# Rows plus heads' sums computed in the last five edge blocks, with a new order of the front and of the blocks

### What is the reference?

```python
xn = _layernorm(x)
z = xn @ W.T
logits = z[src] @ a_src + z[dst] @ a_dst + e_feat @ a_e
alpha = softmax of leaky_relu(logits, 0.2) over the edges of each dst
gnn = segment_sum(alpha[:, None] * z[src], dst)
k, v = _ln(qkv, kln_w, kln_b), _ln(qkv, vln_w, vln_b)   # qkv: xn in 8 heads of 32
kv = einsum('bhnd,bhne->bhde', k, v) / N
mix = einsum('bhnd,bhde->bhne', qkv, kv) + xn
x = x + gnn + mix
x = x + _layernorm(x + moe(...)) # top-2 of 16 experts on _layernorm(x)
```

### What was edited?

The front turns and scores its tiles with four buffers in place of two and a lag of two tiles, and its loads are issued in another order. In the edge blocks the first takes five batches of heads and the next eight one each; the attribute matmuls stand behind all lookups; the last batch's products stand behind the first half of the softmax. The matrix KV is complete early in the tenth block, and in the last five blocks 25 pairs of tiles of x + xn x KV are computed between the lookups and stored as `y0`. The node update loads `y0` and adds only the sums times W; its normalization goes from VectorE to ScalarE.

```diff
--- before.py
+++ after.py
...
+    s.y0 = nc.dram_tensor("rows_without_neighbours", (NP, D), F32, kind="Internal").ap()
...
+        DEEP = 4
+        LATE = 2
+        xnT = sb("n_xnT", [P, DEEP, DC, P], F32)
         lines = sb("n_lines", [PAD, 2, P], F32)
-        pT = [ps(f"n_pT{j}", [P, DC, P]) for j in range(2)]
+        pT = [ps(f"n_pT{j}", [P, DC, P]) for j in range(DEEP)]
         pS = [ps(f"n_pS{j}", [PAD, P]) for j in range(2)]
-        pC = [ps(f"n_pC{j}", [P, PAD]) for j in range(2)]
+        pC = ps("n_pC", [P, PAD])
...
-            for i in range(2, TURNS, 2):
+            for i in range(2, TURNS):
...
+            sp.dma_start(s.srcT[:, :], s.src_cols).then_inc(cols_in, 16)
+            sp.dma_start(s.dst_c[:, :], s.dst_cols).then_inc(cols_in, 16)
+            sp.dma_start(s.dst_by.rearrange("(p e) a -> p (e a)", p=P), s.dst[0:EP].rearrange("(p e) -> p e", p=P)).then_inc(copied, 16)
...
                 act.wait_ge(xnT_done, k + 1)
-                if k >= 2:
-                    act.wait_ge(score_done, k - 1)
-                act.activation(xnT[:, k % 2, :, :], pT[k % 2][:, :, :], ACT.Identity).then_inc(by_act, 1)
+                if k >= DEEP:
+                    act.wait_ge(score_done, k - DEEP + 1)
+                act.activation(xnT[:, k % DEEP, :, :], pT[k % DEEP][:, :, :], ACT.Identity).then_inc(by_act, 1)
...
+            for k in range(NT):
                 turn(k)
-                score(k - 1)
-                if k % G == 3 and k >= G:
+                if k >= LATE + 1:
+                    score(k - LATE - 1)
+                if k % G == 6 and k >= G:
                     to_column(k // G - 1)
-            score(NT - 1)
+            for k in range(NT - LATE - 1, NT):
...
-        heads_of = [tuple(range(3))] + [(b + 2,) for b in range(1, len(batches) - 2)]
-        heads_of += [()] * (NB - len(heads_of))
-        HEADS_END = len(batches) - 2
+        FIRST_HEADS = 5
+        HEADS_END = len(batches) - FIRST_HEADS + 1
+        heads_of = [tuple(range(FIRST_HEADS))] + [(b + FIRST_HEADS - 1,) for b in range(1, HEADS_END)] + [()] * (NB - HEADS_END)
+        pairs_of = [range(i, min(i + 2, NT)) for i in range(0, NT, 2)]
+        MIXES = -(-len(pairs_of) // (NB - HEADS_END))
+        mixes_of = [range(max(0, b - HEADS_END) * MIXES, min(max(0, b + 1 - HEADS_END) * MIXES, len(pairs_of))) for b in range(NB)]
+        assert MIXES <= PER - 2
...
+            rows_of = lambda a, i: a[pairs_of[i][0] * P:(pairs_of[i][-1] + 1) * P, 0:D].rearrange("(q p) d -> p q d", p=P)
+            half = lambda a, i: a[:, i % 2 * 2:i % 2 * 2 + len(pairs_of[i]), :]
+
+            def load_mix(i):
+                sp.dma_start(half(hx, i), rows_of(s.xn, i)).then_inc(y_in[i % 2], 16)
+                sp.dma_start(half(dev, i), rows_of(s.x, i)).then_inc(y_in[i % 2], 16)
...
+                if b == HEADS_END:
+                    sp.wait_ge(kv_done, 1)
+                    load_mix(0)
+                    load_mix(1)
+                for i in mixes_of[b]:
+                    sp.wait_ge(y_added, i + 1)
+                    sp.dma_start(rows_of(s.y0, i), half(y, i)).then_inc(y_out[i % 2], 16)
+                    if i + 2 < len(pairs_of):
+                        load_mix(i + 2)
...
+            def mix_copy(i):
+                n = len(pairs_of[i])
+                dve.wait_ge(y_turned, i + 1)
+                dve.tensor_copy(turned[:, 1, 0:n, :], pTurned[1][:, 0:n, :]).then_inc(y_by_dve, 1)
+
+            def mix_add(i):
+
+                n, at = len(pairs_of[i]), i % 2 * 2
+                dve.wait_ge(y_done, i + 1)
+                if i >= 2:
+                    dve.wait_ge(y_out[i % 2], 16 * (i // 2))
+                dve.tensor_tensor(y[:, at:at + n, :], pMix[i % 2][:, 0:n, :], dev[:, at:at + n, :], ALU.add).then_inc(y_added, 1)
...
                 segments(b, B.R)
-                for c in range(b * PER, (b + 1) * PER):
-                    lookup(c)
+                if b == HEADS_END:
+                    products_of_heads()
+                    dve.sem_inc(kv_done, 1)
+                mixes = mixes_of[b]
+                for k in range(PER):
+                    lookup(b * PER + k)
+                    if 1 <= k <= len(mixes):
+                        mix_copy(mixes[k - 1])
+                    if 2 <= k <= len(mixes) + 1:
+                        mix_add(mixes[k - 2])
                 for i in heads_of[b]:
                     heads_a(i, len(batches[i]))
                     heads_b(i, len(batches[i]))
                     heads_c(i, len(batches[i]))
-                if b == HEADS_END:
-                    products_of_heads()
                 softmax(b, B.R)
                 consume(b, B)
...
+            def mix_copy(i):
+                n = len(pairs_of[i])
+                act.wait_ge(y_turned, i + 1)
+                act.activation(turned[:, 0, 0:n, :], pTurned[0][:, 0:n, :], ACT.Identity).then_inc(y_by_act, 1)
...
+                    mixes = mixes_of[b + 1]
                     for k in range(PER):
                         build(c + k)
+                        if 2 <= k <= len(mixes) + 1:
+                            mix_copy(mixes[k - 2])
...
+            def products(i):
+                pe.wait_ge(nh_ready, i + 1)
+                for q in range(len(batches[i])):
+                    for c in range(DC):
+                        last = pe.matmul(pG[:, c, :], nh[:, q, c, 0:P], nh[:, q, c, :], start=(i == 0 and q == 0 and c == 0), stop=(i == len(batches) - 1 and c == DC - 1))
+                last.then_inc(gram_done, 1)
+
+            def mix_turn(i):
+                pe.wait_ge(y_in[i % 2], 32 * (i // 2) + 32)
+                for q in range(len(pairs_of[i])):
+                    for c in range(DC):
+                        last = pe.transpose(pTurned[c][:, q, :], hx[:, i % 2 * 2 + q, c * P:(c + 1) * P], s.ident[:, :])
+                last.then_inc(y_turned, 1)
+
+            def mix_sum(i):
+                pe.wait_ge(y_by_act, i + 1)
+                pe.wait_ge(y_by_dve, i + 1)
+                if i >= 2:
+                    pe.wait_ge(y_added, i - 1)
+                for q in range(len(pairs_of[i])):
+                    for c in range(DC):
+                        last = pe.matmul(pMix[i % 2][:, q, c * P:(c + 1) * P], turned[:, c, q, :], s.KV[:, c, :], start=True, stop=True)
+                last.then_inc(y_done, 1)
...
-                c = b * PER
-                for k in range(c, c + 2):
-                    look(k)
+                if b == HEADS_END:
+                    pe.wait_ge(diag_ready, DC)
+                    for c in range(DC):
+                        last = pe.matmul(pG[:, c, 0:P], ones[:, :], diag[:, c, :], start=True, stop=True)
+                    last.then_inc(bc_done, 1)
+                mixes = mixes_of[b]
+                for k in range(PER):
+                    look(b * PER + k)
+                    if 2 <= k <= len(mixes) + 1:
+                        mix_sum(mixes[k - 2])
+                    if 1 <= k <= len(mixes):
+                        mix_turn(mixes[k - 1])
                 pe.wait_ge(keys_read, b + 1)
                 pe.wait_ge(attr_in, 16 * b + 16)
                 for m in range(R // 2):
                     at = RM - 2 - 2 * m
                     last = pe.matmul(pScore(0, R), s.apad[:, at:at + R], attr[:, m, :], start=(m == 0), stop=False)
                 last.then_inc(attr_done, 1)
-                for k in range(c + 2, (b + 1) * PER):
-                    look(k)
-                for i in heads_of[b]:
-                    pe.wait_ge(nh_ready, i + 1)
-                    for q in range(len(batches[i])):
-                        for c in range(DC):
-                            last = pe.matmul(pG[:, c, :], nh[:, q, c, 0:P], nh[:, q, c, :], start=(i == 0 and q == 0 and c == 0), stop=(i == len(batches) - 1 and c == DC - 1))
-                    last.then_inc(gram_done, 1)
-                if b == HEADS_END:
-                    pe.wait_ge(diag_ready, DC)
-                    for c in range(DC):
-                        last = pe.matmul(pG[:, c, 0:P], ones[:, :], diag[:, c, :], start=True, stop=True)
-                    last.then_inc(bc_done, 1)
+                for i in heads_of[b][:-1]:
+                    products(i)
                 pe.wait_ge(ssrc_ready, b + 1)
                 pe.wait_ge(looked, (B.t0 + R) // TC)
                 pe.matmul(pScore(0, R), ssrc[:, 0:R], s.ident[:, :], start=False, stop=True)
@@ -1124,6 +1203,9 @@
                     line_of(R, of[0:R, 0:1], of[0:R, P:W1]).then_inc(ends_done, 1)
                     pe.wait_ge(tot1_ready, 2 * b + k + 1)
                     spread(R).then_inc(wide_done, 1)
+                    if k == 0:
+                        for i in heads_of[b][-1:]:
+                            products(i)
...
+        x_t = tiled(s.y0)
...
-            def norms(i):
+            def factors(i):
                 dve.wait_ge(std_ready, i + 1)
-                link(dve.reciprocal(rstd[:, :], std[:, i % 2, :]))
```

(187 more changed lines are left out.)

6 lines of the change are left out of this document (removed).

### What did one profiled run look like?

One profiled execution on the slowest core, in us unless ns is written; L12 is line 12 of the kernel. 1 busy time (PEld: TensorE's weight loads), 2 busy tenths in 40 slices (PEclk: granted clock), 3 DMA queues, 4 the chain that ended last, 5 costly groups with the idle time before them and its releaser, 6 DMA issues. The chain is left out here.

```text
span 1955.7 us, 35079 instructions
## 1 busy us (share of the span) xinstructions
PE 1343.9 (69%) x10997; PEld 1216.8 (62%) x10997; DVE 1032.5 (53%) x3568; ACT 591.8 (30%) x1125; POOL 962.4 (49%) x1001
## 2 busy tenths in 40 slices
PE   5545574664764855746746857784599989989685
PEld 3244573663764745736745746774499988979574
DVE  5546666676666765666776664664122222232166
ACT  4351323213214223232222201221244434434341
POOL 0277776767777667667777710556222222222100
PEclk9756786886876867868868869776799999999897
DMA  7555645546456455454555404479222232242372
GB/s 225 189 158 169 177 128 165 158 131 187 115 163 187 117 161 174 120 156 137 163 174 171 127 20 121 152 214 265 85 68 67 70 101 84 84 146 65 109 232 95
DMA packets 164611, 275.20 MB, mean 141 GB/s; under 512 B 35266, under 2 KB 113838, under 8 KB 162542
## 3 DMA queue, kind: packets, MB, share of 16 engines
q0 software_dynamic: 47552, 130.73, 23.5%
q1 hardware_dynamic: 89548, 101.55, 16.6%
q10 hardware_dynamic: 27378, 41.25, 6.7%
HBM read 230.68 MB, written 43.16 MB: 140 GB/s over the span
## 5 line engine op out<-in xcount | busy, mean ns | idle before, releaser
L778 POOL DMA_INDIRECT rows<-xn_rows,srcT x784 | 759.1, 968 | 370.9 <-issue 235.3
L1142 PE MATMUL g_pA<-g_place,rows 128*128 128x128 f32 x3136 | 383.1, 289 | 46.2 <-DVE g_place L985 46.2
L1142 PEld LDWEIGHTS g_pA<-g_place,rows 128*128 128x128 f32 x3136 | 380.4, 205 | 49.9 <-DVE g_place L985 49.9
L1569 POOL DMA_INDIRECT results<-x_res,x_place x108 | 106.0, 982 | 343.3 <-DVE x_res L1632 343.3
L1030 ACT ACTIVATE g_onehot<-g_low,g_one 128x1024 bf16<-128x1024 bf16 x98 | 112.5, 1148 | 481.3 <-PE g_pR L1077 478.9
L1554 ACT ACTIVATE x_hid<-x_pH,b_sb 128x128 f32<-128x128 f32 x432 | 158.1, 368 | 241.9 <-PE x_pH L1593 217.2
L985 DVE TENSOR_SCALAR g_place<-g_ramp,relT,g_alphaS 128x128 f32<-128x128 f32 x784 | 217.3, 356 | 10.9 <-DVE g_basew L970 8.3
L1593 PEld LDWEIGHTS x_pH<-x_xT,w_sb 128*128 128x128 f32 x1728 | 211.3, 194 | 13.8 <-issue 7.8
L1599 PE MATMUL x_pY<-w_sb,x_hid 128*128 128x256 f32 x864 | 214.9, 392 | 7.0 <-DVE x_res L1632 7.0
L1593 PE MATMUL x_pH<-x_xT,w_sb 128*128 128x128 f32 x1728 | 214.3, 278 | 3.1 <-issue 1.4
L1599 PEld LDWEIGHTS x_pY<-w_sb,x_hid 128*128 128x128 f32 x864 | 157.7, 192 | 30.8 <-issue 7.7
(11 more groups left out here) (291 smaller groups left out, 1655.6 us busy)
## 6 DMA issues: line engine op xcount, KB each, us to landing
g_attr<-in_attr_turned SPq DMA_DIRECT2D x14, 1792.0 KB, 9.0
g_low<-low_digits ACTq DMA_DIRECT2D x98, 256.0 KB
x_rows<-rows_by_expert SPq DMA_DIRECT2D x109, 129.0 KB, 2.0
rows<-xn_rows,srcT POOLq DMA_INDIRECT x784, 3.1
f_res<-results SPq DMA_DIRECT2D x13, 896.0 KB
w_sb<-in_w ACTq DMA_DIRECT2D x18, 512.0 KB, 4.8
w_sb<-in_w SPq DMA_DIRECT2D x14, 512.0 KB, 11.9
xn_rows<-rows SPq DMA_DIRECT2D x7, 903.0 KB, 4.8
```

Of the source, the lines that this page charges most:

```text
L778: pool.indirect_dma_start(s.rows[:, t % RING, :], None, s.xn, bass.IndirectOffsetOnAxis(ap=s.srcT[:, t:t + 1], axis=0)).then_inc(ring[t % ...
L1142: last = pe.matmul(sums_of(n)[:, c, :], s.rows[:, (t + m) % RING, c * P:(c + 1) * P], place[:, n % 4 * WT_TILES + m, :], start=(m == 0 and ...
L1569: pool.indirect_dma_start(s.results, bass.IndirectOffsetOnAxis(ap=place[:, 0:1], axis=0), res[:, :], None).then_inc(res_out, 16)
```

### How fast was the old version?

| what | value |
| --- | --- |
| time, median of 3 runs | 1960.07 us (1958.43 to 1964.17) |
| the profiled execution, its own time | 1957.56 us |
| its span in the profile | 1955.7 us |
| TensorE busy (matmul) | 1343.9 us, 69% |
| VectorE busy | 1032.5 us, 53% |
| GpSimd busy | 962.4 us, 49% |
| ScalarE busy | 591.8 us, 30% |
| mean granted TensorE clock | 0.812 |
| first gather | 83.75 us |
| last gather | 1131.0 us |
| last window of `agg` added | 1182 us |
| first and last scatter of rows to experts | 1226.9 and 1375.2 us |

### What happened to the run time?

New time over old: 1.022, so slower.

The changed kernel takes 2003.47 us (median of 4, 2000.23 to 2010.21) against 1960.95 us before: ratio 1.022, 95% interval 1.019 to 1.0251, so it is slower by 1.9 to 2.5%. The two traces split the difference by where a stage ends. The exponential of a block's softmax on ScalarE, one a block, serves as the clock of the edge stage.

The account below looks back on a forecast made before the run. The edge stage, 84 to 1184 us, was taken to set the time, by the VectorE and TensorE chain or gathers. Terms -48 - 19 - 7 + 6 + 60 = -8 us gave 1952 us, range 1922 to 1988.

Parts of the forecast that it names:

- the price of a bare pair: Last five edge blocks: three of five pairs wait for landings, near 6.5 us each against 2.8; +60 us with start.
- The attribute matmuls: Last five edge blocks: they now stand bare behind the pairs, within the 12 us a block, without their own figure.
- The blocks with heads: Eight edge blocks: head products leave the path, attribute matmuls run beside heads; 6 us each, to gather pace, -48 us.
- The node update: After the edge stage: KV product, transposes and VectorE's normalization go, the loop stays; only about 19 us gained.
- The front: Start of the kernel: deeper buffers gain 7 us.
- The first block: First edge block: two more batches of heads cost 6 us.
- The strongest other side: Late blocks: gathers and one-hots share the DMA engines, bare pairs take 8 us, 23 us more; kernel ends at 1975 us.

### Why was the forecast wrong?

The forecast was a gain of 8 us (1952 us, with 1922 to 1988 us as its range); the kernel became 42.5 us slower, 2003.47 against 1960.95 us.

**Main cause.** In the last five edge blocks each pair of rows is loaded only once the pair two before it is added, and that addition stands behind the copy of the pair between, which itself waits for a landing. So three landings in each block lie bare on the path, TensorE waits 78.7 us for them, and the five blocks take 456.0 us in place of 360.8 us, +95.2 us. With the same loads and work, but the rows of xn loaded when their buffer is turned, those of x when theirs is added, each with a semaphore of its own and x ahead of the store, the kernel took 1941.64 us; with the loads issued earlier still, 1935.16 us, 68.3 us less than the changed kernel. That the issue and its release cost this much is shown: the computing engines' order of work and the bytes were the same. How it divides between the moment of issue, the shared semaphore and the place of the store was not tested.

**The split of the 95.2 us** (profiled time of the five blocks; the kernels in between leave work or loads out, or move the loads; one trace each): with no pairs 354.9 us, 5.9 us under before; the pairs' work with stores and the first loads, +13.0 us (367.9); all loads, each issued as soon as its buffer is free, +16.0 us (383.9); their late issue and common release, +72.1 us (456.0). How much of the 16.0 us is the length of a landing under load and how much the issue points that are left stays open. In the kernel that took 1941.64 us the late blocks took 394.5 us, and with its later loads of x left out 380.4 us, so the traffic may have a share.

**The step that failed** is a size: the price of a bare pair. The mechanism was in the forecast, even the count of three bare pairs in five. A bare pair was put at 6.5 us where a lookup's one-hot takes 2.8 us, so 3.7 us more each, 56 us for fifteen, and nearly all of the 12 us a block. In the trace twelve bare turns lie 8.6 us behind the turn before them in the mean (7.9 to 9.7), and with the later loads left out such turns lie 2.8 us apart: 5.8 us more each, 87 us for fifteen. The late blocks say the same: 456.0 us with these landings, 367.9 us without, 88.1 us. That is 32 of the 35 us by which the late blocks exceed the forecast of 60. The rest of their cost came to 13.0 - 5.9 = 7.1 us against the 4 us that the sum had left. Two parts of the 6.5 us were short:

- The landing, put at 3.9 us. In one loop of the twelfth block it lasts 5.1 us, from the issue of x at 1000.19 to the turn at 1005.29; the median of all loads of x is 5.5 us, that of xn 4.5 us. The 3.9 us came from the loads of the batches of heads, which SyncE issues ahead of the others of their block. Here a store of 256 KB and a load of 256 KB go out just ahead of the load of x, while gathers run. The Trainium skill (DMA: Bandwidth & Descriptors, Anatomy of one DMA) gives for loads that GpSimd issues a fixed 2.0 us or so plus the bytes at 436 GB/s, as an estimate 2.6 us for 256 KB. These loads are issued by SyncE among other traffic, and the measured figures are the ones to use.
- TensorE's clock. The windows view shows what a stretch of bare landings does to it. The columns end with the granted clock, the share of the DMA engines and GB/s; the first stretch is in the adding of windows, the second is three bare pairs:

```profile
core 0: us, PE busy (x) PEld busy (x) DVE busy (x) ACT busy (x) POOL busy (x), PEclk, DMA share, GB/s
945.00:978.00 33.00, 27.39 (x223) 26.92 (x224) 23.14 (x79) 2.94 (x3) 14.90 (x16) 0.83 0.26 75
...
996.50:1017.50 21.00, 10.20 (x102) 9.54 (x103) 6.58 (x13) 6.15 (x9) 16.13 (x17) 0.58 0.72 208
```

The mean granted clock falls from 0.83 to 0.58 of 2.4 GHz, near the lower level of 1.2 GHz, after waits of 5 us. A turn takes 1.11 us there against 0.63 us at the head of the block, and the product with KV 2.06 us against 1.14 us. Of these only the turn stands in the loop from one landing to the next, so the clock's part is about 0.5 us of a bare pair, an estimate from the two durations, against 1.2 to 1.6 us for the landing; the last product of a block adds its own. The Trainium skill (TensorE: Matmul & The Clock Gate, HAM oscillation) says that matmuls which alternate with DMA waits lose the clock; the trace agrees.

**The attribute matmuls** were said to stand bare behind the pairs, but the sum gave them no price: three bare pairs at 3.7 us are already 11.1 of its 12 us a block. They do stand bare, 7.2 us in the twelfth block. Moved into the first landing wait, with all else as in the changed kernel, they gave back 25 us (1978.22 us). Without pairs they cost nothing in their new place, where the blocks wait for the gathers.

**The blocks with heads** were to gain 48 us by the products of the heads leaving the path, down to the pace of the gathers; they gained 42.1 us, 71.4 us a block against 76.7 us. Right, and the traces bear out the reason: TensorE waited 67.5 us ahead of these products in the eight blocks before and has no such wait after, and the 71.4 us are the pace of the gathers (56 of 1.27 us are 71.0). No run tested it alone.

**The node update** was to gain 19 us with its loop left in place. From the last exponential to the last scatter it is 13.7 us shorter, and the logits steps but the last stand 20.0 to 20.8 us apart against 22.2 to 23.2 us. Right in kind; that it is this loop was read from the traces and not tested.

**The front** was to gain 7 us by deeper buffers and lost 3.2 us to the first gather. In both traces TensorE turns and scores one tile per 0.91 us without waiting near the end of the front, in its own order, so the buffers removed no wait there. What cost the 3.2 us was not tested.

**The first block** cost 8.2 us for two more batches (6 forecast).

**The strongest other side** named in the forecast, 8 us for a bare pair and 1975 us, had the right mechanism and nearly the right size (8.6 us measured). The kernel still ended 28 us above it, since the smaller terms all came out worse than forecast too: by the traces the front by 10.2 us, the heads' blocks by 5.9, the node update by 5.3 and the first block by 2.2, with 4.1 us unforecast the other way after the last scatter. With the late blocks at their forecast price, those misses alone would have left the time within the range.

### What carries over to other kernels?

When a load refills a buffer, put its issue behind the instruction that last reads that buffer and nothing later, with a semaphore for each buffer: here one late release for two buffers, with the store ahead of them, cost 62 us with work and bytes unchanged. Before pricing a landing that falls bare, walk the loop of release, issue, landing, use and next release through the written order of each engine, count the TensorE steps in the loop at the lower clock if the waits leave it idle, and take the landing time from a load with the same traffic ahead of it. Independent work that TensorE has anyway belongs into such a wait; 7 us of matmuls placed there gave back 5 us a block.

### What did the runs show of the hardware?

- A stretch of 21 us in which TensorE waited about 5 us between short bursts had a granted clock of 0.58, against 0.83 where it worked steadily; bursts of the same matmuls took 1.8 times as long (1.11 against 0.63 us).
- A load of 256 KB issued right behind a store and another load of 256 KB each, with gathers running, landed in 5.5 us in the median. One of 512 KB with nothing just ahead of it in SyncE's order, though a load of 1792 KB followed within 1.4 us, landed in 3.9 us.
